# A selective-scan kernel: the product du·B computed by VectorE from PSUM instead of by GpSimd from SBUF

### What does this kernel compute?

```python
u = jax.nn.silu(xc + conv_b[None, :, None])
x_dbl = jnp.einsum('ke,bel->bkl', x_proj_w, u)
dt_lo, Bm, Cm = x_dbl[:, :DR], x_dbl[:, DR:DR + DS], x_dbl[:, DR + DS:]
delta = jax.nn.softplus(jnp.einsum('er,brl->bel', dt_proj_w, dt_lo) + dt_proj_b[None, :, None])
A = -jnp.exp(A_log)
def step(state, xs):
    d_t, B_t, C_t, u_t = xs
    dA = jnp.exp(d_t[..., None] * A)
    state = state * dA + (d_t * u_t)[..., None] * B_t[:, None, :]
    y_t = jnp.einsum('ben,bn->be', state, C_t)
    return (state, y_t)
```

### What does the change do?

TensorE broadcasts one state's B at a time, into the first half of a shared bank, and has 16 `bp` items in a slot in place of 8. VectorE multiplies du by that bank directly and waits for its own product before it scans. The copies on ScalarE, the products on GpSimd and the tile bsb are gone. The `bp` items are placed ahead of their state in the schedules; the attention and plain phases are changed as the first and ternary ones are, and one of them is shown.

```diff
-             tmean""".split()) | {f"bp{p}" for p in range(DS // 2)}
+             tmean""".split()) | {f"bp{p}" for p in range(DS)}
...
-        bp0 zn l1d:6 l1g:9 h0 bp1 n:0 l1:9 l1d:7 h1 n:1 l1g:10 l1:10 bp2 n:2 l1d:8 l1x:10 l1d:9 n:3 l1d:10 l1end
-        ffg:0 x1load bp3 n:4 ff:0 ffg:1 n:5 ff:1 ffg:2 ff:2 ffd:0 bp4 n:6 ffg:3 z0 n:7 ff:3 z1 ffd:1 bp5 n:8
...
+        zn l1d:6 l1g:9 h0 bp0 n:0 l1:9 l1d:7 h1 bp1 bp2 n:1 l1g:10 l1:10 bp3 n:2 l1d:8 l1x:10 l1d:9 bp4 n:3
+        l1d:10 l1end ffg:0 x1load bp5 n:4 ff:0 ffg:1 bp6 n:5 ff:1 ffg:2 ff:2 ffd:0 n:6 ffg:3 z0 bp7 n:7 ff:3 z1
...
 # TensorE
-                            for c in range(2):
-                                one = sel[:, 2 * int(kind[2]) + c:2 * int(kind[2]) + c + 1].broadcast_to([96, P])
-                                last = nc.tensor.matmul(M2[:, c, :], one, split_b[2][:, :], start=True, stop=True)
-                            last.then_inc(misc_ready, 1)
+                            one = sel[:, int(kind[2:]):int(kind[2:]) + 1].broadcast_to([96, P])
+                            nc.tensor.matmul(M2[:, 0, :], one, split_b[2][:, :], start=True, stop=True)\
+                                .then_inc(misc_ready, 1)
...
 # ScalarE
-                        elif kind[:2] == "bp":
-                            arrived(slot, kind)
-                            k = s * DS // 2 + int(kind[2])
-                            if k >= 2:
-                                act.wait_ge(dbu_ready, 2 * k - 2)
-                            nc.scalar.activation(bsb[k % 2][:, :, :], M2, ACT.Copy).then_inc(misc_free[bank], 1)
...
 # VectorE
+                            arrived(slot, f"bp{n}")
+                            rank = rnd[slot, f"bp{n}"] % 2
+                            b_row = MISC[rank][:, 0:T].rearrange("p (c n) -> p c n", c=1).broadcast_to([P, KD, T])
+                            nc.vector.tensor_tensor(dBu[n % 2][:, :, :], du[:, :, :], b_row, ALU.mult)\
+                                .then_inc(misc_free[rank], 1)
+                            round_read(dve, slot, f"bp{n}")
                             dve.wait_ge(dA_ready, k + 1)
-                            dve.wait_ge(dbu_ready, k + 1)
                             if k >= 2:
                                 dve.wait_ge(ht_ready, NT * (k - 1))
-                            if n == 0 and slot.ssm[0] == 1 or n in (1, 2) and slot.ssm[0] == 0:
-                                settle()
+                            settle()
...
 # GpSimd
-                    def inputs_of_state(slot, s, n):
-                        k = s * DS + n
-                        if n == 0:
-                            pool.wait_ge(du_ready, s + 1)
-                        round_read(pool, slot, f"bp{n // 2}")
-                        if k >= 2:
-                            pool.wait_ge(scan_done, k - 1)
-                        b = bsb[(k // 2) % 2][:, n % 2:n % 2 + 1, :].broadcast_to([P, KD, T])
-                        nc.gpsimd.tensor_tensor(dBu[n % 2][:, :, :], du[:, :, :], b, ALU.mult).then_inc(dbu_ready, 1)
...
-                        elif kind == "nstart":
-                            inputs_of_state(slot, s, 0)
-                        elif kind == "n" and n < DS - 1:
-                            inputs_of_state(slot, s, n + 1)
```

More of the change, by code:

```diff
@@ L74 @@
         prep ctxload zload xp0 xp1 conv:0 conv:1 u wmax:0 bdt wmax:1 ct dl0 dl1 sp:0 wmax:2 du0 ws0 sp:1 sp:2
[L75 to L78, removed]
@@ L79 @@
-        >xp0 head:0 head:1 >xp1 a0 a1 tmean >conv:0 >conv:1 >score >u >attn""",
+        du1 abs:0 nstart abs:1 wvo:0 zn abs:2 wvo:1 ws1 cvt:0 bp0 bp1 n:0 wvo:2 wvo:3 n:1 z0 bp2 n:2 cvt:1 z1
+        abs:3 cvt:2 abs:4 bp3 bp4 n:3 cvt:3 abs:5 bp5 n:4 cvt:4 bp6 n:5 bp7 n:6 abs:6 cvt:5 cvt:6 cvt:7 abs:7
+        wvo:4 bp8 n:7 abs:8 cvt:8 bp9 n:8 cvt:9 bp10 n:9 cvt:10 abs:9 abs:10 cvt:11 abs:11 bp11 n:10 abs:12
+        cvt:12 bp12 n:11 cvt:13 bp13 n:12 abs:13 abs:14 cvt:14 bp14 n:13 cvt:15 abs:15 bp15 n:14 cvt:16 abs:16
@@ L81 @@
+        cvt:17 n:15 abs:17 abs:18 cvt:18 nend >xp0 head:0 head:1 >xp1 a0 a1 tmean >conv:0 >conv:1 >score >u
+        >attn""",
     "ternary": """
         q k ctxload hmid:0 hmid:1 bdt hmid:2 e0 h0 h1 dl0 x1load e1 dl1 sp:0 t0 ffg:0 ff:0 e2 ffg:1 sp:1 ff:1 t1
-        ffg:2 sp:2 e3 ff:2 ct ffd:0 t2 ffg:3 t3 ff:3 du0 du1 ffd:1 ffg:4 nstart bp0 zn tern:0 tern:1 ff:4 bp1
-        n:0 tern:2 tern:3 ffd:2 n:1 tern:4 tern:5 z0 bp2 n:2 tern:6 tern:7 z1 zload n:3 tern:8 tern:9 ffg:5 bp3
-        n:4 tern:10 tern:11 ff:5 n:5 tern:12 tern:13 ffd:3 bp4 n:6 tern:14 tern:15 ffg:6 ff:6 n:7 tern:16
@@ L86 @@
[L86 to L89, removed]
+        ffg:2 sp:2 e3 ff:2 ct ffd:0 t2 ffg:3 t3 ff:3 du0 du1 ffd:1 ffg:4 nstart zn tern:0 tern:1 ff:4 bp0 bp1
@@ new lines @@
+        n:0 tern:2 tern:3 ffd:2 n:1 tern:4 tern:5 z0 bp2 n:2 tern:6 tern:7 z1 zload bp3 bp4 n:3 tern:8 tern:9
+        ffg:5 bp5 n:4 tern:10 tern:11 ff:5 bp6 n:5 tern:12 tern:13 ffd:3 bp7 n:6 tern:14 tern:15 ffg:6 ff:6 bp8
+        n:7 tern:16 tern:17 ffd:4 bp9 n:8 tern:18 tern:19 ffg:7 bp10 n:9 tern:20 tern:21 ff:7 bp11 n:10 tern:22
+        tern:23 ffd:5 ffg:8 bp12 n:11 tern:24 tern:25 ff:8 bp13 n:12 tern:26 tern:27 ffd:6 bp14 n:13 tern:28
+        tern:29 ffg:9 bp15 n:14 tern:30 tern:31 ff:9 n:15 tern:32 tern:33 tern:34 ffd:7 ffg:10 nend head:0 ff:10
@@ L91 @@
+        ffd:8 ffx:10 head:1 ffd:9 ffd:10 ffend >xp0 >xp1 a0 a1 c0 c1 xattn >conv:0 >conv:1 x3 >score >attn >u""",
     "attention": """
@@ L93 @@
         l1g:4 t0 l1:4 dl1 sp:0 l1d:2 e2 l1g:5 t1 sp:1 l1:5 l1d:3 e3 l1g:6 l1:6 ct l1d:4 t2 l1g:7 t3 sp:2 l1:7
[L94 to L98, removed]
+        du0 du1 hmid:2 l1d:5 l1g:8 nstart l1:8 zn l1d:6 h0 bp0 n:0 l1g:9 l1:9 h1 l1d:7 l1g:10 bp1 bp2 n:1 l1:10
+        bp3 n:2 l1d:8 l1x:10 l1d:9 bp4 n:3 l1d:10 l1end x1load bp5 n:4 ffg:0 ff:0 ffg:1 ff:1 bp6 n:5 ffg:2 ff:2
+        ffd:0 n:6 z0 z1 bp7 bp8 n:7 ffg:3 zload ff:3 bp9 n:8 ffd:1 ffg:4 ff:4 bp10 n:9 ffd:2 ffg:5 bp11 n:10
+        ff:5 ffd:3 bp12 n:11 ffg:6 ff:6 ffd:4 bp13 n:12 ffg:7 ff:7 ffd:5 bp14 n:13 ffg:8 ff:8 ffd:6 bp15 n:14
+        ffg:9 ff:9 n:15 ffd:7 ffg:10 nend head:0 ff:10 ffd:8 ffx:10 head:1 ffd:9 ffd:10 >xp0 >xp1 ffend a0 a1 c0
+        c1 >conv:0 >conv:1 xattn x3 >score >attn >u""",
     "plain": """
@@ L102 @@
         l1:4 l1d:2 sp:1 l1g:5 l1:5 l1d:3 sp:2 l1g:6 l1:6 l1d:4 du0 l1g:7 l1:7 l1d:5 du1 hmid:2 l1g:8 l1:8 nstart
-        bp0 zn l1d:6 l1g:9 h0 bp1 n:0 l1:9 l1d:7 h1 n:1 l1g:10 l1:10 bp2 n:2 l1d:8 l1x:10 l1d:9 n:3 l1d:10 l1end
-        ffg:0 x1load bp3 n:4 ff:0 ffg:1 n:5 ff:1 ffg:2 ff:2 ffd:0 bp4 n:6 ffg:3 z0 n:7 ff:3 z1 ffd:1 bp5 n:8
-        ffg:4 ff:4 ffd:2 ffg:5 n:9 ff:5 bp6 n:10 ffd:3 ffg:6 ff:6 n:11 ffd:4 ffg:7 bp7 n:12 ff:7 ffd:5 n:13
-        ffg:8 ff:8 ffd:6 ffg:9 n:14 ff:9 ffd:7 n:15 ffg:10 nend head:0 ff:10 ffd:8 ffx:10 head:1 ffd:9 ffd:10 >xp0
-        >xp1 ffend a0 a1 c0 c1 >conv:0 >conv:1 xattn x3 >score >attn >u""",
+        zn l1d:6 l1g:9 h0 bp0 n:0 l1:9 l1d:7 h1 bp1 bp2 n:1 l1g:10 l1:10 bp3 n:2 l1d:8 l1x:10 l1d:9 bp4 n:3
+        l1d:10 l1end ffg:0 x1load bp5 n:4 ff:0 ffg:1 bp6 n:5 ff:1 ffg:2 ff:2 ffd:0 n:6 ffg:3 z0 bp7 n:7 ff:3 z1
+        ffd:1 bp8 bp9 n:8 ffg:4 ff:4 ffd:2 ffg:5 bp10 n:9 ff:5 bp11 n:10 ffd:3 ffg:6 ff:6 bp12 n:11 ffd:4 ffg:7
+        bp13 n:12 ff:7 ffd:5 bp14 n:13 ffg:8 ff:8 ffd:6 ffg:9 bp15 n:14 ff:9 ffd:7 n:15 ffg:10 nend head:0 ff:10
+        ffd:8 ffx:10 head:1 ffd:9 ffd:10 >xp0 >xp1 ffend a0 a1 c0 c1 >conv:0 >conv:1 xattn x3 >score >attn >u""",
     "last": """
@@ L122 @@
     "scan": "xp0 xp1 conv u bdt ct dl0 dl1 sp du0 du1 nstart zn n z0 z1 nend head a0 a1 x1load q k e0 e1 e2 e3 t0 t1 t2 t3 "
-            + " ".join(f"bp{p}" for p in range(DS // 2)),
+            + " ".join(f"bp{p}" for p in range(DS)),
     "routed": "score attn hmid h0 h1 ffg ff ffd ffx ffend c0 c1 xattn x3",
@@ L210, in xattn_ffn_kernel @@
         h = [sb(f"h{i}", [P, KD, T]) for i in range(2)]
-        bsb = [sb(f"bsb{i}", [P, 2, T]) for i in range(2)]
         acc = sb("acc", [P, NT, DI])
@@ L307, in xattn_ffn_kernel @@
         w_low = sems("w_low0 w_low1 w_low2")
-        dbu_ready, pl_ready, x1a_done, pool_const = sems("dbu_ready pl_ready x1a_done pool_const")
+        pl_ready, x1a_done, pool_const = sems("pl_ready x1a_done pool_const")
         def rows(b, half):
```

### What did one profiled run look like?

One profiled execution on the slowest core, in us unless ns is written; L12 is line 12 of the kernel. 1 busy time (PEld: TensorE's weight loads), 2 busy tenths in 40 slices (PEclk: granted clock), 3 DMA queues, 4 the chain that ended last, 5 costly groups with the idle time before them and its releaser, 6 DMA issues. The chain is left out here.

```text
span 1588.5 us, 19021 instructions
## 1 busy us (share of the span) xinstructions
PE 1187.6 (75%) x6829; PEld 819.3 (52%) x6829; DVE 1201.5 (76%) x2052; ACT 712.5 (45%) x1448; POOL 462.4 (29%) x323
## 2 busy tenths in 40 slices
PE   3643775667778887888788786788787887778977
PEld 2333453434556555655566454655565454555745
DVE  6999559995799748995799549995899558984223
ACT  3774453214644355444643355434643454433232
POOL 0342023320254204441354104440354114531111
PEclk7755786768888998899889998999889998989999
DMA  9311102220000000100000000100000000000000
GB/s 348 117 58 37 40 12 86 58 71 0 1 28 1 1 14 1 53 1 1 0 28 1 1 15 1 54 1 1 0 28 1 0 1 27 1 1 1 1 0 27
DMA packets 20422, 44.45 MB, mean 28 GB/s; under 512 B 2090, under 2 KB 3626, under 8 KB 20324
## 3 DMA queue, kind: packets, MB, share of 16 engines
q1 hardware_dynamic: 20324, 43.18, 8.3%
HBM read 38.98 MB, written 4.19 MB: 27 GB/s over the span
## 5 line engine op out<-in xcount | busy, mean ns | idle before, releaser
L1283 POOL TENSOR_TENSOR dBu<-du,bsb 128x1024 f32<-128x1024 f32 x128 | 310.6, 2428 | 263.2 <-DVE h L1098 186.9
L1289 POOL TENSOR_TENSOR arena<-arena 128x256 f16<-128x256 f32 (+1 forms) x176 | 134.1, 762 | 811.0 <-ACT arena L718 810.5
L472 PE MATMUL HT<-ident,h 128*128 128x128 f32 x1024 | 181.7, 327 | 223.4 <-DVE acc L913 206.8
L472 PEld LDWEIGHTS HT<-ident,h 128*128 128x128 f32 x1024 | 138.8, 167 | 268.5 <-DVE h L1098 233.8
L710 ACT ACTIVATE dA<-delta,negA 128x256 f32<-128x256 f32 x512 | 217.9, 497 | 114.4 <-DVE h L1098 113.9
L1098 DVE TENSOR_TENSOR_SCAN h<-dA,carry,dBu 128x256 f32<-128x256 f32 x256 | 215.3, 900 | 0.6 <-POOL dBu L1283 0.6
L1098 DVE TENSOR_TENSOR_SCAN h<-dA,dBu 128x256 f32<-128x256 f32 x256 | 204.9, 858 | 0.0
L1118 DVE SCALAR_TENSOR_TENSOR arena<-arena,GU 128x256 f32<-128x256 f32 (+1 forms) x176 | 72.7, 413 | 161.8 <-ACT arena L843 161.8
L913 DVE SCALAR_TENSOR_TENSOR acc<-HT,ct,acc 128x512 f32<-128x512 f32 x256 | 177.8, 733 | 1.4 <-PE HT L472 1.1
L843 ACT ACTIVATE arena<-GU,ghalf 128x256 f32<-128x256 f32 x88 | 41.7, 474 | 264.3 <-PE GU L651 264.3
L649 PE MATMUL GU<-tT,wg_sb 128*128 128x256 f16 x352 | 104.4, 297 | 0.7 <-DVE tT L955 0.7
(11 more groups left out here) (218 smaller groups left out, 2386.8 us busy)
## 6 DMA issues: line engine op xcount, KB each, us to landing
zst<-in_x SPq DMA_DIRECT2D x4, 1024.0 KB, 5.5
x<-in_x SPq DMA_DIRECT2D x8, 512.0 KB, 3.7
out_dram<-x SPq DMA_DIRECT2D x8, 512.0 KB, 2.8
wd_sb<-in_wd SPq DMA_DIRECT2D x1, 2560.0 KB, 24.1
arena<-in_w2T SPq DMA_DIRECT2D x10, 256.0 KB, 3.0
wg_sb<-in_wg SPq DMA_DIRECT2D x1, 2112.0 KB, 11.8
wu_sb<-in_wu SPq DMA_DIRECT2D x1, 2112.0 KB, 17.6
ctx_sb<-in_ctxT SPq DMA_DIRECT2D x4, 512.0 KB, 4.9
```

The lines of the kernel that those rows point to most:

```text
L472: last = nc.tensor.transpose(HT[t][:, e * P:(e + 1) * P], h[n % 2][:, e, t * P:(t + 1) * P], ident[:, :])
L1283: nc.gpsimd.tensor_tensor(dBu[n % 2][:, :, :], du[:, :, :], b, ALU.mult).then_inc(dbu_ready, 1)
L1289: nc.gpsimd.tensor_tensor(pl[c % 3][0:m, :], pb[c % 3][0:m, :], ph[c % 3][0:m, :], ALU.subtract)\
```

### How long did it take before?

| | |
|---|---|
| time, median of 3 runs | 1596.1 us (1594.21 to 1597.6) |
| span of the profiled execution | 1588.5 us |
| VectorE (DVE) busy | 1201.5 us, 76% |
| TensorE (PE) busy | 1187.6 us, 75% |
| ScalarE (ACT) busy | 712.5 us, 45% |
| GpSimd (POOL) busy | 462.4 us, 29% |

### What did the forecast say?

The prediction took VectorE to bound the kernel in the scan slots: 164 us of new products less 80 us of stalls gave +84 us, some 10 us of it perhaps falling into idle time: about 1670 us, range 1638 to 1705 us.

### Did it help?

New time over old: 1.0061, so slower.

The kernel after takes 1605.9 us, median of 4 runs (1600.66 to 1609.92), against 1596.59 us for the kernel before (median of 4 runs as well): a ratio of 1.0061, 95% interval 1.0037 to 1.0086. It is slower by 9 us, where 1670 us was forecast.

What follows compares the result with a forecast made beforehand.

Steps and rivals of the forecast that it cites:

- The bound: In the scan slots: VectorE, 80 to 90% busy and more, bounds the kernel; the other engines are well below it.
- the way that the prediction gave for not being slower: Slots follow the FFN chain; the 84 us vanish in VectorE's idle 387 us, for 1590 us; faster 0.07, same 0.03.
- what VectorE gets back: In VectorE's scans: 96 us of stalls from GpSimd's products, of which 80 us were taken back.
- The price: On VectorE: one 128x1024 product per state, 1.28 us each with operand in PSUM and wait, 164 us for 128.
- The 10 us that were to fall into idle time: Inside the slots: some 10 us of the +84 us may fall into VectorE's idle time.

### Why was the prediction wrong?

**The bound was right.** VectorE was taken as what bounds the scan slots. With GpSimd's product cut away from the kernel before, VectorE's instructions got 142 us shorter and the kernel went from 1596.2 to 1444.2 us; with VectorE's product cut down in the kernel after, 136 us were taken and it went from 1605.9 to 1479.8 us. So the way that the prediction gave for not being slower, that the slots follow the FFN chain and VectorE's extra work vanishes in its idle time for 1590 us, came nearer to the time but is not what happened.

**The step that failed is what VectorE gets back.** The prediction counted only the scans that a GpSimd product holds up, 80 us, by their means against their medians, and put VectorE's other instructions at nothing. The scans gave back 85 us, close to that. But the same products also held VectorE's other work in the slots: the normalising of z, the scan's gate input (28.5 us before, 11.0 after), the rounding of weights (a first step 988 ns before, 451 after), the conversion of FFN weights (1453 to 746 ns), copies of a few elements (254 to 175 ns). Together with the small step ahead of a root that is 55 us more. The kernel before with GpSimd's product cut away lost 54 us in the same instructions, so the product was what held them. Most of it was in the trace of before, in minima, medians and maxima of instructions that the change does not touch. The instructions on z, before and then after (ns min/median/max), show it in two lines:

```profile
L1072 DVE TENSOR_SCALAR zst<-zst,zmv,zrs x32: 399/579/2428, 54.8 to 1321.1; 128x256 f32<-128x256 f32 x32
```

```profile
L1051 DVE TENSOR_SCALAR zst<-zst,zmv,zrs x32: 405/408/415, 53.5 to 1323.7; 128x256 f32<-128x256 f32 x32
```

**The price was a little high.** The prediction put VectorE's new product at 1.28 us with its wait, 164 us in all. It measured 1.214 us, 155.4 us in all. VectorE's idle time did not grow for the wait, nor for TensorE's broadcast standing directly ahead of the product.

**The 10 us that were to fall into idle time did not.** VectorE was idle for 382.7 us before and 380.4 us after.

**The main cause, outright.** The change swaps one price on VectorE for another of nearly the same size. Before, GpSimd's products held VectorE's instructions for about 140 us; after, VectorE makes the products itself for 155 us. The difference, 155 - 85 - 55 = +15 us by VectorE's groups, is the measured 9 us of time, to within what the runs vary. That the 140 us are stalls and not waits for data is shown by unread products: two per state, put on GpSimd in the kernel after, brought the scans from 348 us (with one per state) to 436 us, though VectorE waits for none of them.

**How long a scan is held.** The trace of the kernel before shows it scan by scan. Of its 512 scans, 85 began while a product ran, and they account for 86 of the 97 us by which all scans together exceed their medians. Of the 85, 81 lasted longer than their median by the time that the product still had to run, to within 0.2 us; the other four fell into one product that took 4.60 us where 2.36 us is usual, while they kept their length. The product was each time that of the next state: a state's own product was over at least 0.23 us before its first scan, so these scans had their data.

**What made the stalls invisible.** The held time stands inside the instruction's own duration, not as idle time before it: VectorE was idle before scans for 0.6 us in all, and the profile counts it as busy. In this timeline of the kernel before, the four scans at 801.35 take 3.51 us where 2.42 us is usual, while the two sums into acc at 800.03, which read PSUM, keep their usual 1.40 us, though the same GpSimd product (800.20 to 802.57) began during the first and ran through the second:

```profile
800.03 1.40 DVE L913 SCALAR_TENSOR_TENSOR acc<-HT,ct,acc 128x512 f32<-128x512 f32 x2
```

The Trainium skill, SBUF — State Buffer, section Who interferes with whom, says that VectorE and GpSimd share a pair of SBUF ports, that a VectorE instruction with two SBUF inputs contends with a GpSimd instruction that reads SBUF, that copies and tensor_scalar can contend as well, that a VectorE instruction with at most one SBUF input and outside the two-port modes does not, and that of two that contend the later one blocks until the first is done. The traces agree: scans with both inputs in SBUF were held (up to 2780 ns before, 1179 ns after), so was the one-input normalising of z (up to 2428 ns, then 415 ns), and the new product with one input in PSUM stayed at 1195 to 1218 ns, though 50 of the 128 began while an unread GpSimd product ran. They also show GpSimd as the later one: the 16 products of before that began within a scan took 2.58 to 2.81 us, where 2.36 us is usual. Whether a GpSimd instruction that only writes would hold a scan stays open: with a memset of 0.95 us in the place of the unread product, scans hardly ever met it.

### What carries over to other kernels?

Work on GpSimd that VectorE never waits for may still be paid for by VectorE, within the durations of its instructions: compare mean and maximum with the minimum for all of VectorE's groups in the stage, not only for those near the change, before pricing a move. Here 140 us of stalls stood against a price of 155 us for doing the work on VectorE. Where such work must stay on GpSimd, what counts is what VectorE does while it runs: one unread product per state, which fell mostly on instructions reading PSUM, cost 13 us in the scans and 43 us of time; two of them, one behind the other, reached the scans and cost 88 us more there and 138 us more of time.

### What did the runs show of the hardware that was not expected?

- Not every VectorE instruction on SBUF was held. The statistics of z take 674 to 687 ns in the kernel before, also with a product beside them (one began at 779.10 us, and four statistics from 777.42 us take 2.46 us), while the tensor_scalar of only 128x4 at 780.33 us, still beside that product, took 1.13 us, where it takes 0.17 us undisturbed.
- GpSimd's product of 128x1024 float32 took 2.36 us from du and B, and 1.89 us with both inputs a repeated 128x128 constant.
- A GpSimd memset of 0.95 us, which reads nothing, lengthened VectorE's carry copies and the normalising of z, by 3 us in sum each.
